# Query products of two heads made side by side in 32-row tiles of TensorE, a scratch buffer for each head, other shared banks for the outputs

**Trace summary.** One profiled execution on the slowest core, in us unless ns is written; L12 is line 12 of the kernel. 1 busy time (PEld: TensorE's weight loads), 2 busy tenths in 40 slices (PEclk: granted clock), 3 DMA queues, 4 the chain that ended last, 5 costly groups with the idle time before them and its releaser, 6 DMA issues.

```text
span 1263.0 us, 30275 instructions
## 1 busy us (share of the span) xinstructions
PE 1155.1 (91%) x9584; PEld 647.3 (51%) x9584; DVE 914.7 (72%) x2173; ACT 635.7 (50%) x1330; POOL 364.2 (29%) x347
## 2 busy tenths in 40 slices
PE   3789999999999999999999999999999999998822
PEld 2436455555655555554655455565555555554412
DVE  3566766777778777777877878777877777776476
ACT  1245564655555554545555554555556464554411
POOL 2000020324233232424243242423323242424121
PEclk8689999999999999999999999999999999999956
DMA  3342323232413323231423323242332322130000
GB/s 107 96 123 74 104 79 95 79 109 78 117 51 91 97 82 94 78 114 45 127 68 85 100 70 106 73 118 54 88 100 81 95 79 74 46 103 10 18 17 17
DMA packets 81893, 102.36 MB, mean 81 GB/s; under 512 B 11700, under 2 KB 61364, under 8 KB 81844
## 3 DMA queue, kind: packets, MB, share of 16 engines
q1 hardware_dynamic: 81844, 101.72, 28.4%
HBM read 63.41 MB, written 23.07 MB: 68 GB/s over the span
## 4 chain that ended last, share of the span: by engine, by line
PE 72%; DVE 14%; issue 5%; ACT 2%; DVEq 1%; POOL 1%; POOLq 0%; ACTq 0%
PE SH L732 12%; PE O L685 10%; PE MX L655 9%; PE ST L670 8%; PE SH L721 6%; PE SH L692 4%; PE SH L760 4%; PE MX L659 3%; PE ST L673 3%; PE SH L713 3%; PE SH L749 2%; DVE mx L998 2%; DVE outb L1217 1%; PE SH L814 1%; PE SH L803 1%
## 5 line engine op out<-in xcount | busy, mean ns | idle before, releaser
L998 DVE TENSOR_REDUCE mx<-MX 128x1 f32<-128x384 f32 (+3 forms) x704 | 435.1, 637 | 152.0 <-PE MX L659 140.2
L857 ACT ACTIVATE PT<-ST 128x512 f32<-128x512 f32 (+1 forms) x704 | 361.2, 557 | 134.4 <-PE ST L673 133.6
L655 PE MATMUL MX<-KT,QT 96*128 96x512 f16 (+3 forms) x1024 | 255.8, 303 | 5.7 <-DVE mx L998 5.2
L670 PE MATMUL ST<-QT,KT 98*128 98x512 f16 (+1 forms) x704 | 236.1, 363 | 3.3 <-ACT PT L857 1.8
L685 PE MATMUL O<-PT,V 128*32 128x512 f32 (+3 forms) x2048 | 181.0, 442 | 6.6 <-ACT PT L857 6.3
L659 PE MATMUL MX<-maskneg,identb 128*128 128x128 bf16 (+2 forms) x704 | 172.8, 245 | 0.0
L673 PE MATMUL ST<-masknegT,identb 128*128 128x128 bf16 (+2 forms) x704 | 172.0, 244 | 0.0
L597 POOL TENSOR_TENSOR trs<-tve,mhalf 128x16 f32<-128x16 f32 x30 | 87.1, 2902 | 290.9 <-DVE tve L1154 290.9
L655 PEld LDWEIGHTS MX<-KT,QT 96*128 96x128 f16 x1024 | 91.6, 98 | 145.2 <-issue 67.3
L732 PE MATMUL SH<-PT,ones 128*32 128x512 f32 (+3 forms) x2048 | 152.7, 439 | 6.2 <-DVE mlo L1077 5.3
L732 PEld LDWEIGHTS SH<-PT,ones 128*32 128x32 f32 x2048 | 60.4, 110 | 95.1 <-issue 73.6
(11 more groups left out here) (174 smaller groups left out, 1484.8 us busy)
## 6 DMA issues: line engine op xcount, KB each, us to landing
QT<-q_scratch SPq DMA_DIRECT2D x128, 256.0 KB, 3.8
adj_i<-adj SPq DMA_DIRECT2D x16, 1024.0 KB, 6.5
q_scratch<-qhi SPq DMA_DIRECT2D x64, 128.0 KB
q_scratch<-qlo SPq DMA_DIRECT2D x64, 128.0 KB
mrep<-nonzero_scratch SPq DMA_DIRECT2D x64, 128.0 KB
xin<-x SPq DMA_DIRECT2D x16, 256.0 KB, 2.9
x2ring<-x SPq DMA_DIRECT2D x16, 256.0 KB, 2.5
KT<-khi SPq DMA_DIRECT2D x128, 32.0 KB, 3.1
```

The lines of the kernel that those rows point to most:

```text
L655: nc.tensor.matmul(MX[:, mx_bank(n, pos), i * w:i * w + w], QT[0:96, n, e0 + i, P * c:P * c + P], KT[0:96, n, 0:w], start=(i == 0), stop=F ...
L670: nc.tensor.matmul(bank, KT[:, n, P * t:P * t + P], QT[0:98, n, e0:e0 + ne, P * t:S], start=True, stop=False)
L857: nc.scalar.activation(PT[:, n % 2, a:a + ne * w], ST[:, (11 * n + c) % 2, 0:ne * w], ACT.Exp, scale=SCALE).then_inc(exp_done, 1)
L998: nc.vector.tensor_reduce(mx[:, n % 2, e0:e0 + ne, c], tile, AX.X, ALU.max).then_inc(mx_free, 1)
```

**Timings so far.**

| | before |
|---|---|
| time, median of 3 runs | 1264.25 us |
| the profiled execution's own time | 1265.07 us |
| its span in the trace | 1263.0 us |
| TensorE matmul busy (PE) | 1155.1 us, 91% |
| VectorE busy (DVE) | 914.7 us, 72% |
| ScalarE busy (ACT) | 635.7 us, 50% |
| granted TensorE clock, 400 to 700 us and 700 to 1000 us | 1.00 |
| PE busy in 400 to 700 us | 292.78 of 300 us |
| chain that ended last | PE 72%, DVE 14% |
| query products (PE, line 713), x128 | 71.6 us busy |

**Computes.**

```python
sx = jnp.einsum('bsh,ndh->bnsd', x, hl_w) + hl_b[None, :, None, :]
q = jnp.einsum('bnsd,neod->bneso', sx, wq)          # per head: 512 x 32 times 32 x 128
k = jnp.einsum('bnsd,nod->bnso', sx, wk)
v = jnp.einsum('bnsd,nod->bnso', sx, wv)
scores = jnp.einsum('bnesd,bntd->bnest', q, k) * d ** 0.5 + causal
att = jax.nn.softmax(scores, axis=-1)
qkv = jnp.einsum('bnest,bntd->bnesd', att, v)
```

**Patch.** The queries of batch v+1 are all made in round v: heads 0 and 1 together in block 2, heads 2 and 3 together in block 3. Before, blocks 2 and 3 made heads 0 and 1 of the next batch, and blocks 0 and 1 of the next round made heads 2 and 3 of that same batch, one at a time. Each product takes only its head's 32 rows of `sxT` and of the weights, so the two of a pair stand in different row tiles; they go to the two shared banks, and TensorE waits for both banks before the first. `qhi` and `qlo` hold two heads, the scratch holds four, and the product list has other slots and banks.

```diff
-    ("mT", 0, 0, 1), ("q", 0, 1, 0), ("nat0", 0, 1, 1), ("nat1", 0, 3, 1), ("xnT", 0, 7, 0), ("L", 0, 7, 1),
+    ("mT", 0, 0, 1), ("nat0", 0, 1, 0), ("nat1", 0, 3, 1), ("xnT", 0, 7, 0), ("L", 0, 7, 1),
...
-    ("mT", 1, 0, 1), ("q", 1, 2, 0), ("msg0", 1, 2, 1), ("msg1", 1, 2, 0), ("nat0", 1, 5, 1), ("nat1", 1, 6, 1),
+    ("mT", 1, 0, 1), ("msg0", 1, 2, 0), ("msg1", 1, 2, 1), ("nat0", 1, 5, 0), ("nat1", 1, 6, 1),
...
-    ("xn2T", 2, 0, 0), ("h2", 2, 1, 1), ("sxT", 2, 3, 0), ("h2_b", 2, 3, 1), ("mT", 2, 4, 1), ("q", 2, 6, 0),
-    ("L", 2, 7, 1), ("nat0", 2, 8, 0), ("LT", 2, 8, 1), ("kT", 2, 10, 0), ("nat1", 2, 11, 1),
-    ("mT", 3, 1, 0), ("nat0", 3, 3, 1), ("q", 3, 4, 0), ("foT", 3, 7, 1), ("L", 3, 7, 0), ...
+    ("xn2T", 2, 0, 0), ("h2", 2, 1, 1), ("sxT", 2, 3, 0), ("h2_b", 2, 3, 1), ("mT", 2, 4, 1), ("qa", 2, 6, 0), ("qb", 2, 6, 1),
+    ("L", 2, 8, 0), ("nat0", 2, 8, 1), ("LT", 2, 10, 0), ("kT", 2, 11, 1), ("nat1", 2, 12, 0),
+    ("mT", 3, 1, 0), ("nat0", 3, 3, 1), ("qa", 3, 5, 0), ("qb", 3, 5, 1), ("L", 3, 7, 0), ("foT", 3, 7, 1), ("foT_b", 3, 8, 1),
...
-    "stats2": (1, 5), "xn2": (1, 11), "nz": (3, 10), "gate": (2, 12), ...
+    "stats2": (1, 5), "xn2": (1, 11), "nz": (3, 10), "gate": (2, 13), ...
...
-        wq_s = sb("wq_s", [P, NH, NE * D])
+        wq_s = wp_s[:, WP["wq"]]
+        qhi = sb("qhi", [P, 2, S], F16)
+        qlo = sb("qlo", [P, 2, S], F16)
...
-                        nc.tensor.matmul(dst, wq_s[:, n, :], sxT[:], start=True, stop=True).then_inc(full, 1)
+                    elif name == "qa":
+                        done("sxT", 2)
+                        both = [shared(q, k) for q in ("qa", "qb")]
+                        for q, (dst, full) in zip(("qa", "qb"), both):
+                            n = pair_head(q, k)
+                            r = slice(D * n, D * n + D)
+                            nc.tensor.matmul(dst, wq_s[r], sxT[r], start=True, stop=True).then_inc(full, 1)
...
+                        wait(act, q_out[n % 2], ((v + 1) * 2 + n // 2) * 32)
+                        nc.scalar.copy(qhi[:, n % 2], src).then_inc(qhi_done, 1)
...
+                        dve.wait_ge(qhi_done, (v + 1) * 4 + n + 1)
+                        nc.vector.tensor_tensor(qlo[:, n % 2], src, qhi[:, n % 2], ALU.subtract).then_inc(free, 1)
```

More of the change, by code:

```diff
@@ L40 @@
 TAIL_LAG = 3
-LOOK = 2
 X2_RING, MIX_RING = 8, 4
@@ L120, in has @@
     def has(self, name, k):
-        if name in ("xnT", "hu0", "hu1", "msg0", "msg1", "xn2T", "sxT", "kT", "v"):
+        if name in ("xnT", "hu0", "hu1", "msg0", "msg1", "xn2T", "sxT", "qa", "qb", "kT", "v"):
             return self.prep
@@ L128, in has @@
             return self.pair
-        return {"q": self.query(k), "mT": self.block(k, 1), "nat0": self.block(k, 3), "nat1": self.block(k, 3),
+        return {"mT": self.block(k, 1), "nat0": self.block(k, 3), "nat1": self.block(k, 3),
                 "L": self.block(k, 3), "LT": self.block(k, 3)}[name]
-    def query(self, k):
-        return self.att if k < NH - LOOK else self.prep
     def block(self, k, lag):
@@ L230, in ahead, with pair_head @@
     return (v, k + lead) if k + lead < NH else (v + 1, k + lead - NH)
+def pair_head(name, k):
+    return 2 * (k - 2) + (name == "qb")
 def head(v, k, lag):
@@ L315, in build @@
         mixring = sb("mixring", [P, MIX_RING, C * H])
-        qhi = sb("qhi", [P, S], F16)
-        qlo = sb("qlo", [P, S], F16)
+        wq_s = wp_s[:, WP["wq"]]
+        qhi = sb("qhi", [P, 2, S], F16)
+        qlo = sb("qlo", [P, 2, S], F16)
         QT = sb("QT", [P, NH, NE, S], F16)
@@ L364, in build @@
         SH = ctx.enter_context(nc.psum_tensor("SH", [P, 2, 512], F32))
-        q_dram = nc.dram_tensor("q_scratch", (2, 2, D, NE, S), F16, kind="Internal").ap()
+        q_dram = nc.dram_tensor("q_scratch", (NH, 2, D, NE, S), F16, kind="Internal").ap()
         nz_dram = nc.dram_tensor("nonzero_scratch", (P, S), BF16, kind="Internal").ap()
@@ L372, in build @@
         placed = sem("weights_placed")
-        q_out = sem("q_in_scratch")
+        q_out = [sem(f"q_in_scratch{i}") for i in range(2)]
         nz_out = sem("nonzero_in_scratch")
@@ L464, in body @@
                                      ).then_inc(m_in[n], 16)
[L465 to L473, removed]
+                    if k >= 2 and ph.prep:
+                        store_query(ph, v, k, "qa")
+                        store_query(ph, v, k, "qb")
                     if k == 1 and ph.prep:
@@ L497, in keep, with store_query @@
                 sp.dma_start(dst, src).then_inc(done, 16)
+            def store_query(ph, v, k, name):
+                n = pair_head(name, k)
+                bank, c = use_count(ph, v, name, k)
+                ready(sh_free[bank], c + 1)
+                ready(q_in[n], (v + 1) * 32)
+                for r, part in enumerate((qhi, qlo)):
+                    sp.dma_start(q_dram[n, r].rearrange("d e s -> e d s"), part[:, n % 2]).then_inc(q_out[n % 2], 16)
             def load_query(b, n):
-                ready(q_out, (b * 4 + n + 1) * 32)
+                ready(q_out[n % 2], (b * 2 + n // 2 + 1) * 32)
                 ready(st_full, (b - 1) * 44 + (n + 1) * 11)
@@ L503, in load_query @@
                     sp.dma_start(QT[2 * D * half:2 * D * half + 2 * D, n].rearrange("p e s -> p (e s)"),
-                                 q_dram[n % 2].rearrange("r d e s -> (r d) (e s)")).then_inc(q_in[n], 16)
+                                 q_dram[n].rearrange("r d e s -> (r d) (e s)")).then_inc(q_in[n], 16)
             def load_keys(b, n):
@@ L696, in side @@
                     for name, uk, us, _ in USES:
-                        if (uk, us) != (k, s) or not ph.has(name, k):
+                        if (uk, us) != (k, s) or not ph.has(name, k) or name == "qb":
                             continue
@@ L872, in read @@
                         nc.scalar.activation(mhi[:], src[0:J, 0:P], ACT.Identity, scale=1.0 / MSCALE).then_inc(mhi_done, 1)
-                    elif name == "q":
-                        b, n = ahead(v, k, LOOK)
+                    elif name in ("qa", "qb"):
+                        n = pair_head(name, k)
                         src, _ = full(name, k)
-                        wait(act, q_out, (b * 4 + n) * 32)
-                        nc.scalar.copy(qhi[:], src).then_inc(qhi_done, 1)
+                        wait(act, q_out[n % 2], ((v + 1) * 2 + n // 2) * 32)
+                        nc.scalar.copy(qhi[:, n % 2], src).then_inc(qhi_done, 1)
                     elif name == "L":
@@ L970, in place @@
                                             src.unsqueeze(1).to_broadcast([P, NH, D]), b4, ALU.mult)
-                nc.vector.tensor_tensor(wq_s[:], wp_s[:, WP["wq"]].unsqueeze(1).to_broadcast([P, NH, NE * D]),
-                                        blocks[:].unsqueeze(2).to_broadcast([P, NH, NE * D]), ALU.mult)
                 nc.vector.tensor_copy(fgT_s[:, 0:NH], wp_s[:, WP["fgate"]])
@@ L1078, in read @@
                                                        op0=ALU.mult, op1=ALU.subtract).then_inc(free, 1)
-                    elif name == "q":
-                        b, n = ahead(v, k, LOOK)
+                    elif name in ("qa", "qb"):
+                        n = pair_head(name, k)
                         src, free = full(name, k)
-                        dve.wait_ge(qhi_done, b * 4 + n + 1)
-                        nc.vector.tensor_tensor(qlo[:], src, qhi[:], ALU.subtract).then_inc(free, 1)
+                        dve.wait_ge(qhi_done, (v + 1) * 4 + n + 1)
+                        nc.vector.tensor_tensor(qlo[:, n % 2], src, qhi[:, n % 2], ALU.subtract).then_inc(free, 1)
                     elif name == "kT":
```

**After the run.** The edit cost 6.2% of the run time.

The changed kernel takes 1343.01 us, the median of four runs (1340.48 to 1344.43), against 1264.2 us before: a ratio of 1.0625, 95% interval 1.0611 to 1.0638. It is 79 us slower. The profiled execution took 1342.1 us, its span 1340.1 us.

What follows compares the result with a forecast made beforehand. TensorE was taken to bound the kernel, by its work and its waits on two shared banks. Losing 17 us over twelve rounds and gaining about 1 us in each of four earlier ones gave 13 us slower: 1277 us, range 1245 to 1300.

Steps and rivals of the forecast that it cites:

- Row tiles run side by side: Query products: a pair in row tiles costs about 1.0 us; 4 x 0.96 becomes 2 x 1.0, 1.8 us less per round.
- The pair of block 2 waits for the bank that the transposed maxima hold: In block 2 the pair, ready at 640.00, needs bank 1, held until VectorE has made mlo: about 1.7 us late.
- L, the sums of the exponentials, follows too closely on the pair of block 2: In block 2, L awaits the first query's copy and subtraction, starting near 644.2 instead of 641.76: 2.2 us lost.
- Block 0 gains 0.2 us: In block 0 a product of 0.96 us goes, but nat0 then waits for Om: 0.2 us gained.
- Block 1 gains 0.96 us: In block 1 the query product goes, and its whole 0.96 us is gained.
- Block 3 loses 0.4 us: In block 3, L again follows the pair closely: an estimated 0.4 us lost.
- the sum of 1.4 us lost per round: All blocks together: about 1.4 us lost per round in the twelve rounds where the tail's work delays mlo, 17 us.

**Why the prediction was right on the direction and wrong on the size.**

The prediction said 1277 us, in a range of 1245 to 1300; 1343.0 was measured, against 1264.2 before. In the changed kernel two query products stand together as a pair, in block 2 and in block 3 of each round, and a pair takes both shared banks. The main cause of the measured outcome is the new order on the two shared banks of PSUM: TensorE's waits rose from 1.54 us in a round of 72 us to 6.90 us in one of 78 us, and its clock, at 2.4 GHz throughout the middle of the span before (0.0 us not granted from 80 to 1080 us), fell to 1.2 GHz 14 times there. With the places of a few products and VectorE steps moved so that these waits go, and the row tiles kept, the kernel took 1262.2 us, 0.999 of the time before; with the row tiles undone and the new places kept it took 1339.6 us. So the direction was right, and for a reason that the prediction gave in part; most of the size came from waits and a clock that it did not count.

- **Row tiles run side by side** (forecast: a pair at about 1.0 us). Right: the product after the pair starts 1.06 us later, against 0.96 us after a single product. The Trainium skill, page "TensorEngine Tiling (Array Packing)", section "Key Properties", says that tiles work independently and can multiply in parallel; the trace agrees, four matmul records in 1.13 us where two took that long.
- **The pair of block 2 waits for the bank that the transposed maxima hold** (forecast: 1.7 us late). Right: 1.69 us in 12 rounds; the bank is free when VectorE has made mlo, the remainder of the maxima. With VectorE's tail steps put behind the pair, that wait went and the time fell by 37.6 us; added alone to the old kernel, the same wait cost 18.7 us.
- **L, the sums of the exponentials, follows too closely on the pair of block 2** (forecast: some 2.5 us from the pair's start to L's). Right: 2.59 us, of which 0.81 us is idle. The Trainium skill, page "TensorEngine Tiling (Array Packing)", section "Performance Considerations", says that tiling speeds up the products but not their way out of PSUM, which can become the limit; the trace agrees, since L waits there for the copy and the remainder of the pair's first query, whose bank it takes.
- **Block 0 gains 0.2 us.** Right in kind: the 0.96 us of the query product turned into a longer wait of nat0, the first half of the masked outputs, for VectorE's masking step (Om): 1.75 us, where it waited 0.87 us for mlo before, which leaves 0.1 us.
- **Block 1 gains 0.96 us.** Right: its product is gone (0.91 us from its start to the next), and no wait of TensorE came in its place there.
- **Block 3 loses 0.4 us.** Mis-sized. The step looked only at L behind the pair, and L does not wait there. The pair itself waits 1.24 us a round, because its second bank holds nat0, whose copy waits for GpSimd's product; the old query product did not use that bank.
- **Missed: two small products (kT, nat1) and VectorE's gate step, which waits for nat1, stand a slot later in block 2.** The late gate holds up ScalarE's exponentials, and the value products wait 1.41 us a round instead of 0.37. Moving these back, and nat0 of block 0 two slots later, took the kernel from 1343.0 to 1314.5 us.
- **Missed: the clock.** The sum took every product at the duration of the old trace, where the granted clock was 1.00. The new stalls dropped it: behind 1.69 and 0.81 us of waiting L takes 4.06 us instead of 2.36, and from 80 to 1080 us 25.7 us of the clock were not granted. This is the largest part that the prediction had no term for. With the 1.69 us stall gone only 5.1 us are missing.

So the step that failed is the sum of 1.4 us lost per round: the round grew by 6.10 us. The sum put the value products' wait and the clock at nothing, without a reason, and took block 3 too small. Of the missing 4.7 us, 1.0 us is the value products' wait (1.41 instead of 0.37), some 0.9 us the pair of block 3, and 2.2 us the clock (15.4 us not granted in the seven rounds in which the 6.10 us were measured). The remaining 0.5 us or so is spread over small shortfalls of the other terms and over steps between products, and was not isolated.

**What to carry to other kernels.**

When products share a few buffers in a fixed order, check the buffers before counting what a faster product saves: for each moved item, ask who held the bank before, what that holder's reader waits for in turn, and who takes the bank next. Taking two buffers at once makes the later of two releases count, so the slowest reader of either sets the start. And where one engine is near full, price a new stall with the clock in mind: here, when the stall of 1.69 us in front of the pair was taken away, 20 us of waiting went and 20.6 us of a lower clock with it.

**What the runs showed of the hardware that was not expected.**

In these runs the lower clock of TensorE did not follow the sum of its waits. With 5.67 us of waits in a round, none of them the 1.69 us in front of the pair, 5.1 us of clock were missing from 80 to 1080 us and none from 404 us on; with 4.53 us of waits, among them 1.69 us and another 0.3 to 0.8 us close behind it, 27.3 us were; with 1.69 us in front of a single query product and nothing behind it, 3.4 us. Nor was it only this pair of waits: with full rows in the new places, 1.69 us in front of the pair and no wait behind it did not drop the clock once, but the 1.74 us in front of nat0 did in eight rounds. What decides between a wait that drops the clock and one that does not is not shown. In the changed kernel TensorE was busy 1.79 of 2.60 us in the stretch before L fell to half speed, and the clock was back by the end of L.
